# Moving index loads, a bias load, softmax masking and destination scaling between queues and engines of a two-layer graph kernel

## The chip, the cores and the metric

The kernel runs on one core of a Trainium2 chip. The metric is device time in microseconds (us): the median of the runs shown. Engines are named as in the profile: PE (TensorE), PEld (its weight loads), DVE (VectorE), ACT (ScalarE), POOL (GpSimd), SP (SyncE, which here only issues DMAs). A `q` behind a name marks an engine's queue issuing a DMA.

## The reference

There are 100,000 nodes of 64 features and 25,000 edges sorted by destination.

```python
h = relu(layernorm(x))                         # node rows
# layer 0
msg   = relu(h[src] + edge_attr @ W_edge) + 1e-7
exp_s = exp(msg - segment_max(msg, dst)[dst])
alpha = exp_s / (segment_sum(exp_s, dst)[dst] + 1e-16)
agg   = segment_sum(msg * alpha, dst)
z     = (agg + h) @ W1
z     = (z - mean(z)) * rsqrt(var(z) + 1e-5) * gamma + beta   # statistics over all nodes
x     = x + relu(z) @ W2
# layer 1
h     = relu(layernorm(x))
neigh = segment_sum(h[src], dst) / count(dst)
out   = x + relu(concat(h, neigh) @ W + b)
```

## The kernel before, in words

Node rows are worked in 49 chunks of 2048 rows (`NODES`, 16 tiles of 128 rows each). Edges are padded and laid out as two halves, and worked in 14 chunks of 14 tiles (`EC = 14`, `ET = 14`, 896 columns on 128 partitions). Each engine has one instruction stream, written out by hand, and engines meet only at semaphores. A helper `run(e, part, step, lag)` calls `step` for each chunk number c; in it `at(0)` is chunk c, `at(-1)` the one before, and so on. So an operation placed under `at(-2)` works on a chunk two steps late. `lag` says how many extra steps are run at the end.

The stages, in order:

1. **Index stage.** DVE fills three buffers (L1102). SP loads the edge indices with 11 DMAs (L478 to L490). DVE turns them into floats and marks where segments end (L1103 to L1117), PE transposes them (L701), DVE writes the tables `src_idx`, `dst_idx`, `put_idx`, `seg_end` (L1121, L1122) and the flags `goes_on8` (L1128). POOL's first gather waits for `idx_made`, PE's node loop for all eight tables.
2. **First node pass** (`NODES`, `first_nodes`): layer norm of each chunk. DVE does row sum (L1143), square sum (L1155), centring (L1148), reciprocal (L1160), scaling with relu (L1181); ACT does squares and root; PE does products and transposes; SP loads x (L496) into four buffers and stores the result. Among these, SP's `weights()` loads the weights and last the bias (L512), and `keep_flags()` waits for the flags, stores them (L519), waits until they have landed, and loads them back for all partitions (L523). x loads of chunk 4 and later stand behind it on SP.
3. **Source stage** (`SOURCES`): layer norm of gathered source rows, and messages.
4. **Softmax stage** (`EDGES`, `soften`). After a reverse scan for the maximum, DVE's step is `argument(c)`, `end_rows(c-3)`, `running_sums(c-1)`, `newton(c-2)`, `aggregated(c-2)`. ACT's step is `exponent(c)`, `inverse(c-1)`; `inverse` is a logarithm (L1004) and an exponential (L1006), both in PSUM, each after a load of its activation table. PE transposes the aggregate (L780). `end_rows` (L1301) multiplies the transposed aggregate by `seg_end`, so that only the last edge of a segment carries it.
5. **Destination stage** (`DESTS`): layer norm of gathered destination rows. DVE's step c is row sum(c), square sum(c-1), centre(c), `invert(c-1)`, `norm(c-1)`, `gram_input(c-1)` (L1334), `sum_dest(c-1)` (L1341). SP's step (`dest_io`) is `load_dest(c)` (L596), then `store_dest(c-2)` (L618):

```python
def store_dest(ch):
    e.wait_ge(dest_summed, ch.c + 1)      # sum_dest(ch) on DVE
    ...
def dest_io(at):
    if at(0) and not early(at(0)):
        load_dest(at(0))                  # into xb[c % 2]
    if at(-2):
        store_dest(at(-2))
```

Chunks 0 and 1 are loaded early. Steps 12 to 15 of SP also issue the first loads of the second node pass (L607, L608).
6. **Statistics.** From the Gram matrix DVE, PE and ACT work out the batch norm's scale and shift (L1362 to L1399, `bn_ready`). Between these stand the steps of the segment counts (L1366 to L1391); PE then fills two PSUM banks with the bias (L842, `o_opened`), for which ACT's second pass waits.
7. **Second node pass** (`second` over `NODES`), then **second edge pass** (`second` over `SECONDS`): hidden product (L810), activation (L1041), second product (L853), residual (L1445), layer norm, output. PE's `first_product` of half 1 waits for DVE's `first_residual` of half 0, as both use one bank.

POOL runs beside all this: gathers of source and destination rows (L412), scatter of the aggregate (L438, waits for `agg_rows`), gather of the aggregate (L412), scatter of the final destination rows (L455). SP writes 50 pieces of zeros for the scatter (L577) behind the first two destination loads.

Of the kernel before, what the change touches and what calls it, by code (L numbers as in the profile page):

```python
# [34 lines left out]
P = 128  # L35
# [67 lines left out]
def build(nc, x, src, dst, edge_attr, w_edge, w1, gamma, beta, w2, w_out, b_out, out):  # L103
# [43 lines left out]
    with ExitStack() as ctx:  # L147
# [9 lines left out]
        def sem4(name):  # L157
# [112 lines left out]
        ea_turned, ea_copied, msg_made, run_made, edges_set, v_made = \  # L270
            (sem(n) for n in ("ea_turned", "ea_copied", "msg_made", "run_made", "edges_set", "v_made"))
# [192 lines left out]
        def _(e):  # L464
# [9 lines left out]
            e.wait_ge(raw_filled, 3)  # L474
            last = HT - 1
            full = last * P
            for buf, ap in ((raw[0], src), (raw[1], dst)):
                e.dma_start(buf[0:HT, 0:P], ap[0:HALF].rearrange("(t p) -> t p", p=P)).then_inc(raw_in, 16)  # L478
                e.dma_start(buf[0:last, P:2 * P], ap[HALF:HALF + full].rearrange("(t p) -> t p", p=P))\
                    .then_inc(raw_in, 16)  # L480
                e.dma_start(buf[last:HT, P:P + TAIL], ap[HALF + full:E].rearrange("(t p) -> t p", t=1))\
                    .then_inc(raw_in, 16)
            e.dma_start(raw[2][0:last, 0:P], dst[1:1 + full].rearrange("(t p) -> t p", p=P)).then_inc(raw_in, 16)
            e.dma_start(raw[2][last:HT, 0:P - 1], dst[1 + full:HALF].rearrange("(t p) -> t p", t=1))\
                .then_inc(raw_in, 16)
            e.dma_start(raw[2][0:last, P:2 * P], dst[HALF - 1:HALF - 1 + full].rearrange("(t p) -> t p", p=P))\
                .then_inc(raw_in, 16)
            e.dma_start(raw[2][last:HT, P:P + TAIL + 1], dst[HALF - 1 + full:E].rearrange("(t p) -> t p", t=1))\
                .then_inc(raw_in, 16)
            e.dma_start(border_raw[:, :], dst[HALF - 1:HALF + 1].rearrange("(o p) -> o p", o=1).to_broadcast([P, 2]))\  # L490
                .then_inc(raw_in, 16)

# [9 lines left out]
            def weights():  # L502
                e.wait_ge(const_made, CONSTS)
                for m, w in ((we_blk, w_edge), (wa_blk, w_out[0:D, :]), (wb_blk, w_out[D:2 * D, :])):
# [7 lines left out]
                e.dma_start(bias_sb[:, :].rearrange("p (t d) -> p t d", d=D),  # L512
                            b_out.rearrange("(a t d) -> a t d", a=1, t=1).to_broadcast([P, 8, D]))\
                    .then_inc(bias_in, 16)
# [85 lines left out]
            with e.Fori(0, ZEROS) as i:  # L600
                zero(i)
            e.wait_ge(agg_made, EC)
# [92 lines left out]
        def _(e):  # L695
# [8 lines left out]
            e.matmul(psum[0:HT, 4, 0:P], flip[0:HT, 0:HT], flt[4][0:HT, P:2 * P], start=True, stop=True)\  # L704
# [80 lines left out]


# [41 lines left out]
            e.wait_ge(cnt_step, 4)  # L828
            e.transpose(ps_t[1][0:2, 0:HT], row_ends[0:HT, :], ident[0:HT, 0:HT])
            e.transpose(ps_t[1][0:2, P:P + HT], row_open[0:HT, :], ident[0:HT, 0:HT]).then_inc(cnt_turned, 1)  # L830
# [3 lines left out]
            e.matmul(ps_o[:, 0:1], gram_w[:, :], ones_col[:, :], start=True, stop=True).then_inc(stat_ps, 1)  # L834
            e.matmul(ps_t[0][:, 0:1], w1_dup[:, :], sum_c, start=True, stop=True).then_inc(stat_ps, 1)
            e.wait_ge(cnt_step, 7)
            e.transpose(ps_t[1][0:HT, 2 * P:2 * P + 2], carry_row[:, 0:HT], ident[0:2, 0:2]).then_inc(cnt_carried, 1)
            e.wait_ge(bn_ready, 1)
            e.wait_ge(bias_in, 16)
            e.wait_ge(cnt_step, 8)  # L840
            for bank in (ps_o, ps_t[1]):
                mm = e.matmul(bank[:, :], ident[:, :], bias_sb[:, :], start=True, stop=True)  # L842
            mm.then_inc(o_opened, 1)


# [47 lines left out]
            def second(at):  # L893
# [40 lines left out]
        def _(e):  # L934
            e.wait_ge(const_made, CONSTS)
# [79 lines left out]
            run_flat(EDGES, soften, lag=1)  # L1015
# [83 lines left out]
        def _(e):  # L1099
# [3 lines left out]
            e.wait_ge(raw_in, 16 * 11)  # L1103
            for n in range(3):
                e.tensor_copy(flt[n][0:HT, 0:P], raw[n][0:HT, 0:P]).then_inc(idx_step, 1)
                e.tensor_copy(flt[n][0:HT, P:2 * P], raw[n][0:HT, P:2 * P][:, ::-1]).then_inc(idx_step, 1)
            e.wait_ge(idx_step, 6)
            e.tensor_scalar(flt[3][0:HT, :], flt[1][0:HT, :], float(N - 1), None, ALU.min).then_inc(idx_step, 1)
            e.tensor_tensor(flt[4][0:HT, :], flt[1][0:HT, :], flt[2][0:HT, :], ALU.not_equal)\
                .then_inc(idx_step, 1)  # L1110
            e.wait_ge(idx_step, 8)
            e.scalar_tensor_tensor(out=flt[5][0:HT, :], in0=flt[1][0:HT, :], scalar=-float(N),
                                   in1=flt[4][0:HT, :], op0=ALU.add, op1=ALU.mult).then_inc(idx_step, 1)
            e.wait_ge(idx_step, 9)
            e.tensor_scalar(flt[5][0:HT, :], flt[5][0:HT, :], float(N), None, ALU.add).then_inc(idx_step, 1)
            e.wait_ge(idx_step, 10)
            e.tensor_scalar(flt[2][0:HT, :], flt[5][0:HT, :], float(N), None, ALU.is_lt).then_inc(idx_float, 1)  # L1117
            e.wait_ge(idx_turned, 1)
            for n, to in enumerate((src_idx, dst_idx, put_idx, seg_end)):
                v = to[:, :].rearrange("p (j a) -> p a j", a=2)  # L1120
                e.tensor_copy(v[:, 0, :], psum[:, n, 0:HT]).then_inc(idx_made, 1)  # L1121
                e.tensor_copy(v[:, 1, :], psum[:, n, HT:2 * HT][:, ::-1]).then_inc(idx_made, 1)  # L1122
            e.wait_ge(flipped, 1)
            e.tensor_scalar(goes_on[0:HT, 0, :], flt[4][0:HT, 0:P], -1.0, 1.0, ALU.mult, ALU.add).then_inc(flags_made, 1)
            e.tensor_scalar(goes_on[0:HT, 1, :], psum[0:HT, 4, 0:P], -1.0, 1.0, ALU.mult, ALU.add)\
                .then_inc(flags_made, 1)
# [178 lines left out]
            def soften(at):  # L1305
# [4 lines left out]
                if done:  # L1310
                    end_rows(done)
# [242 lines left out]
```

## Time and profile before

| what | value |
|---|---|
| runs | 1443.18, 1444.91, 1453.4 us; median 1444.91 |
| profiled execution | 1454.93 us, of which span 1453.2 us |
| PE, PEld busy | 1006.7 us (69%), 817.2 us (56%) |
| DVE busy | 1175.6 us (81%) |
| ACT busy | 771.3 us (53%) |
| POOL busy | 991.6 us (68%) |
| DMA | 277.56 MB, mean 191 GB/s |
| mean granted TensorE clock | 0.849 |

The span runs from the first to the last instruction; the execution's own time is 1.7 us more. Shares are averages over stages that have different limits, so the stage tells more than the total. The stages in the trace: index work to 21.9 us, first node pass to about 260, sources to about 367, reverse scan to 397, softmax to 568.3, destinations to 666.8, statistics to 675.8, second node pass to about 1110, second edge pass to the end.

### The profile page before, as it was taken

How to read it: one execution, taken by the hardware profiler on the slowest of the kernel's cores; microseconds unless marked ns; L12 is line 12 of the kernel's file. 1: busy time of each engine (PE TensorE's matmuls, PEld its weight loads, DVE VectorE, ACT ScalarE, POOL GpSimd, SP SyncE). 2: the span in 40 equal slices, each digit the busy share in tenths (PEclk: the TensorE clock that was granted, in tenths of full speed). 3: DMA queues.
4: the chain of work that ended last, by engine and by line, in shares of the span. 5: the costliest groups of instructions: out<-in, count | busy, mean ns of one | idle time of the engine just before them, and what ended most of it. 6: DMA issues, size and time to landing. Idle time of an engine off the chain costs nothing. (4 is left out here: it accounts for less than half of the span.)

```text
span 1453.2 us, 22712 instructions
## 1 busy us (share of the span) xinstructions
PE 1006.7 (69%) x6779; PEld 817.2 (56%) x6779; DVE 1175.6 (81%) x1320; ACT 771.3 (53%) x1769; POOL 991.6 (68%) x1052
## 2 busy tenths in 40 slices
PE   1566666676001112457999999999997899889971
PEld 1556665554001112444787787787886677776761
DVE  3799999688998887985788888888887587888780
ACT  2688888555044443111566666666665455555540
POOL 4777777677877777777777777777720066766675
PEclk9799999899555555755799999999999898998995
DMA  2888887987992112554456676667764355454520
GB/s 75 264 280 286 276 287 270 275 238 212 381 409 84 51 50 65 156 179 147 138 197 203 207 235 237 226 224 238 235 224 136 123 161 160 146 168 147 163 73 16
DMA packets 148045, 277.56 MB, mean 191 GB/s; under 512 B 51448, under 2 KB 81502, under 8 KB 147870
## 3 DMA queue, kind: packets, MB, share of 16 engines
q1 hardware_dynamic: 113278, 227.11, 46.1%
q0 software_dynamic: 34720, 49.90, 12.4%
q8 instruction: 20, 0.33, 0.1%
q14 instruction: 27, 0.22, 0.1%
HBM read 156.48 MB, written 121.97 MB: 192 GB/s over the span
## 5 line engine op out<-in xcount | busy, mean ns | idle before, releaser
L853 PEld LDWEIGHTS psum<-w_sb,yb 128*128 128x128 f32 x2352 | 284.7, 198 | 79.1 <-issue 70.8
L455 POOL DMA_INDIRECT out_dram<-reg_m,put_idx x196 | 195.0, 995 | 180.3 <-issue 158.2
L853 PE MATMUL psum<-w_sb,yb 128*128 128x64 f32 x2352 | 297.5, 281 | 16.3 <-DVE x1b L1445 15.6
L1041 ACT ACTIVATE yb<-psum,vecs 128x1024 f32<-128x1024 f32 (+1 forms) x154 | 179.4, 1165 | 127.8 <-PE psum L810 123.1
L412 POOL DMA_INDIRECT gb<-in_x_dram,dst_idx x196 | 199.7, 1019 | 62.0 <-issue 62.0
L438 POOL DMA_INDIRECT agg_tab<-reg_m,put_idx x196 | 196.4, 1002 | 62.4 <-issue 62.4
L412 POOL DMA_INDIRECT gb<-in_x_dram,src_idx x196 | 185.9, 949 | 74.0 <-issue 59.5
L412 POOL DMA_INDIRECT gb<-agg_tab,src_idx x196 | 185.8, 948 | 62.4 <-issue 59.4
L713 PE MATMUL psum<-hb 128*128 128x129 f32 x784 | 107.1, 292 | 91.7 <-DVE hb L1181 91.7
L713 PEld LDWEIGHTS psum<-hb 128*128 128x128 f32 x784 | 97.7, 202 | 102.9 <-DVE hb L1181 90.9
L882 PE MATMUL psum<-wa_blk,h1t 128*128 128x128 f32 x980 | 153.1, 288 | 0.2 <-ACT h1t L1048 0.2
L882 PEld LDWEIGHTS psum<-wa_blk,h1t 128*128 128x128 f32 x980 | 129.2, 197 | 37.1 <-ACT h1t L1048 35.6
L780 PE MATMUL psum<-ident,yb 128*128 128x128 f32 x98 | 24.6, 428 | 168.3 <-DVE yb L1295 168.3
L810 PE MATMUL psum<-reg_a,w_dup 64*128 64x512 f32 x392 | 115.8, 668 | 1.4 <-ACT yb L1041 1.4
L780 PEld LDWEIGHTS psum<-ident,yb 128*128 128x128 f32 x98 | 19.0, 222 | 173.2 <-DVE yb L1295 120.4
L943 ACT ACTIVATE sq<-xc 128x64 f32<-128x64 f32 x392 | 94.4, 242 | 36.0 <-DVE xc L1148 36.0
L1459 DVE TENSOR_REDUCE st<-sq 128x16 f32<-128x1024 f32 (+1 forms) x77 | 89.7, 1165 | 28.9 <-ACT sq L1060 28.9
L1181 DVE SCALAR_TENSOR_TENSOR hb<-xc,psum 128x1024 f32<-128x1024 f32 (+1 forms) x77 | 90.1, 1171 | 9.3 <-DVE psum L1160 3.2
L1445 DVE TENSOR_TENSOR reg_a<-psum,reg_a 128x512 f32<-128x512 f32 x98 | 67.3, 687 | 36.3 <-PE psum L853 36.2
L1470 DVE SCALAR_TENSOR_TENSOR hb<-xc,psum 128x1024 f32<-128x1024 f32 (+1 forms) x77 | 90.3, 1173 | 7.4
L945 ACT ACTIVATE sq<-xc 128x512 f32<-128x512 f32 (+1 forms) x77 | 56.7, 736 | 54.4 <-DVE xc L1148 54.4
L1060 ACT ACTIVATE sq<-xc 128x1024 f32<-128x1024 f32 (+1 forms) x77 | 78.1, 1015 | 13.5 <-DVE xc L1453 10.2
(185 smaller groups left out, 2118.0 us busy)
## 6 DMA issues: line engine op xcount, KB each, us to landing
reg_a<-in_x_dram SPq DMA_DIRECT2D x98, 512.0 KB, 6.0
ht_node<-reg_m SPq DMA_DIRECT2D x49, 512.0 KB, 3.2
reg_a<-ht_node SPq DMA_DIRECT2D x49, 512.0 KB, 5.1
agg_tab<-zeros SPq DMA_DIRECT2D x50, 500.0 KB, 10.7
out_dram<-reg_a SPq DMA_DIRECT2D x48, 512.0 KB, 3.0
xb<-x_src SPq DMA_DIRECT2D x28, 448.0 KB, 3.6
xb<-x_dst SPq DMA_DIRECT2D x28, 448.0 KB, 3.5
x_src<-gb POOLq DMA_DIRECT2D x14, 448.0 KB
```

The lines of the kernel that those rows point to most:

```text
L412: e.indirect_dma_start(gb[c % 2][:, t * D:(t + 1) * D], None, table, bass.IndirectOffsetOnAxis(ap=idx[:, tile_cols(c, t)], axis=0),).then_ ...
L438: e.indirect_dma_start(agg_tab, bass.IndirectOffsetOnAxis(ap=put_idx[:, tile_cols(c, t)], axis=0), reg_m[:, c * W + t * D:c * W + (t + 1) ...
L455: e.indirect_dma_start(out, bass.IndirectOffsetOnAxis(ap=put_idx[:, tile_cols(c, t)], axis=0), dest_x1[c % 4][:, t * D:(t + 1) * D], None, ...
L713: e.matmul(ps_g[:, 0:P + 1], hb[ch.s][:, j, 0:P], hb[ch.s][:, j, :], start=(first and j == 0), stop=False, skip_group_check=True)
L810: mm = e.matmul(ps_z[:, a, 0:n * P], w1_dup[a * D:(a + 1) * D, :], h[a * D:(a + 1) * D, :], start=True, stop=True)
L853: mm = e.matmul(w_bank(ch, u)[:, (2 * j + a) * D:(2 * j + a + 1) * D], yb[u][:, (a * 4 + j) * P:(a * 4 + j + 1) * P], w2_sb[:, :], start=T ...
L882: mm = e.matmul(o, h1t[u][:, j * P:(j + 1) * P], wa_blk[:, :], start=False, stop=(j == n - 1), skip_group_check=True)
L943: e.activation(sq[:, t * D:(t + 1) * D], xc[ch.s][:, t * D:(t + 1) * D], ACT.Square, accum_out=st[ch.s][:, 1, t:t + 1])
L1041: e.activation(yb[u][:, :].rearrange("p (a q) -> p a q", a=2)[:, :, 0:n * P], ps_z[:, :, 0:n * P], ACT.Relu, bias=shift_c, scale=scale_c). ...
L1181: e.scalar_tensor_tensor(out=hb[ch.s][:, 0:ch.pairs, 0:P], in0=pair_rows(xc[ch.s], ch), scalar=0.0, in1=across(ch, ps_rstd), op0=ALU.max, ...
L1459: e.tensor_reduce(st[ch.s][:, 1, 0:ch.tiles], tile_rows(sq, ch), AX.X, ALU.add).then_inc(l_ssq, 1)
L1470: e.scalar_tensor_tensor(out=hb[ch.s][:, 0:ch.pairs, 0:P], in0=pair_rows(xc[ch.s], ch), scalar=0.0, in1=across(ch, ps_rstd2), op0=ALU.max, ...
```

## The change

- The 11 index loads are issued by ACT rather than SP, before ACT's wait for the constants.
- DVE's index work is split into three functions and put inside the first node pass: `index_numbers` in step 1, `index_tables` in step 2, `index_flags` in step 3, each before that step's row sum. Step 0 (row sum and centring of chunk 0) now comes before them.
- The bias load moves from `weights()` to behind the zeros; PE's bias products (`o_opened`) move from behind the statistics to behind the softmax stage.
- `end_rows` moves from DVE to ACT: one multiply of 896 columns becomes 14 `Copy` activations of 64 columns with a per-partition scale. ACT's logarithm now writes to `xc` and comes ahead of the next chunk's exponential.
- In the destination stage `norm` (scaling with relu) moves from DVE to ACT: one instruction of 896 columns becomes 14 `Relu` activations of 64 columns with a scale. `gram_input` and `sum_dest` on DVE go from one step late to two steps late. SP's `dest_io` is as it was.
- The count steps move behind `bn_ready` on DVE; their transposes on PE move into step 1 of the second node pass (`turn_counts`).

```diff
@@ sync
-            e.wait_ge(raw_filled, 3)
-            (11 index loads)
@@ weights()
-                e.dma_start(bias_sb[:, :]...).then_inc(bias_in, 16)
@@ behind the zeros
             with e.Fori(0, ZEROS) as i:
                 zero(i)
+            e.dma_start(bias_sb[:, :]...).then_inc(bias_in, 16)
@@ tensor, behind run(e, EDGES, turn_agg, lead=2)
+            e.wait_ge(bias_in, 16)
+            e.wait_ge(agg_made, EC)
+            e.wait_ge(agg_rows, EC)
+            for bank in (ps_o, ps_t[1]):
+                mm = e.matmul(bank[:, :], ident[:, :], bias_sb[:, :], start=True, stop=True)
+            mm.then_inc(o_opened, 1)
@@ tensor, statistics
-            e.wait_ge(cnt_step, 4)
-            e.transpose(ps_t[1][0:2, 0:HT], row_ends...)
-            e.transpose(ps_t[1][0:2, P:P + HT], row_open...).then_inc(cnt_turned, 1)
...
-            e.wait_ge(cnt_step, 7)
-            e.transpose(ps_t[1][0:HT, 2 * P:2 * P + 2], carry_row...).then_inc(cnt_carried, 1)
             e.wait_ge(bn_ready, 1)
-            e.wait_ge(bias_in, 16)
-            e.wait_ge(cnt_step, 8)
-            (the bias products)
+            def turn_counts():
+                (the three transposes with their waits, into ps_t1[0])
@@ tensor, second()
                     hidden_product(now, 0)
+                if now and now.part is NODES and old is None and ago:
+                    turn_counts()
                 if ago:
                     first_product(ago, 1)
@@ scalar
+            e.wait_ge(raw_filled, 3)
+            (11 index loads)
             e.wait_ge(const_made, CONSTS)
...
-            def inverse(ch, last):
+            def logarithm(ch, last):
                 e.wait_ge(e_summed, ch.c + 1)
                 if last:
                     e.wait_ge(sums_linked, 2)
+                e.activation(xc[ch.s][:, 0:W], reg_m[:, cols(ch)], ACT.Ln, bias=soft_eps).then_inc(inv_guess, 1)
+            def inverse(ch):
                 wait_past(e, agg_made, ch.c)
-                e.activation(ps_inv, reg_m[:, cols(ch)], ACT.Ln, bias=soft_eps).then_inc(inv_guess, 1)
                 e.wait_ge(inv_guess, ch.c * 2 + 1)
-                e.activation(ps_inv, ps_inv, ACT.Exp, scale=-1.0).then_inc(inv_guess, 1)
+                e.activation(ps_inv, xc[ch.s][:, 0:W], ACT.Exp, scale=-1.0).then_inc(inv_guess, 1)
+            def end_rows(ch):
+                e.wait_ge(agg_turned, ch.c + 1)
+                for t in range(ET):
+                    at = ch.c * ET + t
+                    act = e.activation(reg_m[:, at * D:(at + 1) * D], ps_agg[:, t * D:(t + 1) * D], ACT.Copy,
+                                       scale=seg_end[:, at:at + 1])
+                act.then_inc(agg_rows, 1)
             def soften(at):
+                if at(-1):
+                    logarithm(at(-1), last=at(0) is None)
                 if at(0):
                     exponent(at(0))
                 if at(-1):
-                    inverse(at(-1), last=at(0) is None)
+                    inverse(at(-1))
+                if at(-2):
+                    end_rows(at(-2))
+            def scale_dest(ch):
+                e.wait_ge(ln_rstd, ch.g + 1)
+                e.wait_ge(h_out[ch.s], (ch.w + EC // 2) * 16)
+                for t in range(ET):
+                    act = e.activation(hb[ch.s][:, t // 2, (t % 2) * D:(t % 2 + 1) * D],
+                                       xc[ch.s][:, t * D:(t + 1) * D], ACT.Relu, scale=st[ch.s][:, 3, t:t + 1])
+                act.then_inc(dest_h, 1)
             def first_dests(at):
                 (root(c-1), square(c) as before)
+                if at(-1):
+                    scale_dest(at(-1))
@@ vector, first_nodes()
+                if ago and at(-2) is None:
+                    index_numbers()
+                if at(-2) and at(-3) is None:
+                    index_tables()
+                if at(-3) and at(-4) is None:
+                    index_flags()
                 if now:
                     row_sum(now)
@@ vector, soften()
-                if done:
-                    end_rows(done)
@@ vector, first_dests()
-                now, ago = at(0), at(-1)
+                now, ago, old = at(0), at(-1), at(-2)
                 if now:
                     row_sum(now)
                 if ago:
                     square_sum(ago)
                 if now:
+                    wait_past(e, dest_h, now.c - 1)
                     centre(now)
                 if ago:
-                    invert(ago)
-                    norm(ago)
-                    gram_input(ago)
-                    sum_dest(ago)
-            run(e, DESTS, first_dests, lag=1)
+                    invert_dest(ago)
+                if old:
+                    gram_input(old)
+                    sum_dest(old)
+            run(e, DESTS, first_dests, lag=2)
@@ vector, statistics: the count steps now stand behind the line that increments bn_ready
```

## Rows read from the trace of the kernel before

**Rows 1.** Windows by stage: PE, PEld, DVE, ACT, POOL busy, clock, DMA share, GB/s.

```profile
52.70:260.50 207.80, 135.96 (x1080) 125.57 (x1080) 194.97 (x229) 168.71 (x903) 158.75 (x172) 0.97 0.84 282
...
397.30:568.30 171.00, 25.70 (x102) 19.98 (x102) 146.67 (x116) 76.89 (x71) 130.11 (x138) 0.50 0.38 137
568.30:666.80 98.50, 46.45 (x200) 42.00 (x200) 90.40 (x100) 18.88 (x29) 76.40 (x73) 0.64 0.55 166
```

**Rows 2.** Timeline, one destination step: start, duration, engine, line, idle before and releaser.

```profile
589.18 1.09 DVE L1341 TENSOR_TENSOR hb<-hb,reg_m 128x896 f32<-128x896 f32 x1
590.19 1.09 DVE L1143 TENSOR_REDUCE psum<-xb 128x14 f32<-128x896 f32 x1
590.47 0.59 SPq L618 DMA_DIRECT2D h_dst<-hb  x1
591.41 0.35 SPq L596 DMA_DIRECT2D xb<-x_dst  x1
...
593.55 1.09 DVE L1181 SCALAR_TENSOR_TENSOR hb<-xc,psum 128x896 f32<-128x896 f32 x1
594.95 1.09 DVE L1334 SCALAR_TENSOR_TENSOR x1b<-hb,reg_m 128x896 f32<-128x896 f32 x1 [0.32 <-DVE hb L1181]
...
597.09 1.08 DVE L1143 TENSOR_REDUCE psum<-xb 128x14 f32<-128x896 f32 x1
```

**Rows 3.** Issue to landing of L596, 568 to 650 us (the line's own view).

```profile
DMA to landing us min/median/max: 4.1/4.3/6.2
```

**Rows 4.** Timeline, load and row sum of the last destination chunk.

```profile
647.79 0.42 SPq L596 DMA_DIRECT2D xb<-x_dst  x1
...
653.97 1.10 DVE L1143 TENSOR_REDUCE psum<-xb 128x14 f32<-128x896 f32 x1 [1.65 <-DMA xb<-x_dst]
```

**Rows 5.** Groups of instructions: count, busy us, mean ns, idle before them, releaser.

```profile
L1301 DVE TENSOR_TENSOR reg_m<-psum,seg_end 128x896 f32 (+1 forms) x14 | 15.3, 1092 | 16.5 <-PE psum L780 16.5
L943 ACT ACTIVATE sq<-xc 128x64 f32<-128x64 f32 x392 | 94.4, 242 | 36.0 <-DVE xc L1148 36.0
```

**Rows 6.** Timeline, one softmax step.

```profile
449.86 1.15 DVE L1252 TENSOR_TENSOR reg_m<-reg_a,reg_m  x1
...
450.03 1.28 ACT L1004 ACT_TABLE_LOAD   x1 [2.35 <-DVE yb L1295]
...
452.35 1.28 ACT L1006 ACT_TABLE_LOAD   x1
...
458.62 0.92 ACT L996 ACTIVATE psum<-reg_m 128x896 f32<-128x896 f32 x1 [4.07 <-DVE reg_a L1267]
...
461.82 1.08 DVE L1252 TENSOR_TENSOR reg_m<-reg_a,reg_m  x1
```

**Rows 7.** Timeline of the index stage and of the first node chunks.

```profile
15.28 0.23 DVE L1105 CAST reg_m<-reg_m 98x128 f32<-98x128 int32 x1 [13.50 <-DMA border_raw<-in_dst_dram]
...
21.79 10.34 SPq L519 DMA_DIRECT2D same_tab<-goes_on  x2
...
21.94 1.21 DVE L1143 TENSOR_REDUCE psum<-reg_a 128x16 f32<-128x1024 f32 x1
...
41.96 0.39 SPq L496 DMA_DIRECT2D reg_a<-in_x_dram  x1
...
52.68 1.23 DVE L1143 TENSOR_REDUCE psum<-reg_a 128x16 f32<-128x1024 f32 x1 [6.90 <-DMA reg_a<-in_x_dram]
```

**Rows 8.** DMA issues: the bias load, its size and its time to landing.

```profile
bias_sb<-in_L_gnn_b_dram SPq DMA_DIRECT2D x1, 256.0 KB, 16.3
```

**Rows 9.** Timeline, from the statistics into the second node pass.

```profile
675.79 1.21 ACT L1041 ACTIVATE yb<-psum,vecs 128x1024 f32<-128x1024 f32 x1 [4.70 <-PE psum L842]
...
682.96 0.69 DVE L1445 TENSOR_TENSOR reg_a<-psum,reg_a 128x512 f32<-128x512 f32 x1 [7.90 <-PE psum L853]
...
684.77 3.67 PE L853 MATMUL psum<-w_sb,yb 128*128 128x64 f32 x16
```

**Rows 10.** Timeline, POOL's last store of the gathered aggregate.

```profile
1066.08 0.58 POOL L419 DMA_DIRECT2D agg_src<-gb  x1 [2.51 <-DMA gb<-agg_tab,src_idx]
```

More of the change, by code:

```diff
@@ L703, in _ @@
             mm.then_inc(idx_turned, 1)
-            e.matmul(psum[0:HT, 4, 0:P], flip[0:HT, 0:HT], flt[4][0:HT, P:2 * P], start=True, stop=True)\
+            e.matmul(psum[0:HT, 5, 0:P], flip[0:HT, 0:HT], flt[4][0:HT, P:2 * P], start=True, stop=True)\
                 .then_inc(flipped, 1)
@@ L934, in _ @@
         def _(e):
+            e.wait_ge(raw_filled, 3)
+            last = HT - 1
+            full = last * P
+            for buf, ap in ((raw[0], src), (raw[1], dst)):
+                e.dma_start(buf[0:HT, 0:P], ap[0:HALF].rearrange("(t p) -> t p", p=P)).then_inc(raw_in, 16)
+                e.dma_start(buf[0:last, P:2 * P], ap[HALF:HALF + full].rearrange("(t p) -> t p", p=P))\
+                    .then_inc(raw_in, 16)
+                e.dma_start(buf[last:HT, P:P + TAIL], ap[HALF + full:E].rearrange("(t p) -> t p", t=1))\
+                    .then_inc(raw_in, 16)
+            e.dma_start(raw[2][0:last, 0:P], dst[1:1 + full].rearrange("(t p) -> t p", p=P)).then_inc(raw_in, 16)
+            e.dma_start(raw[2][last:HT, 0:P - 1], dst[1 + full:HALF].rearrange("(t p) -> t p", t=1))\
+                .then_inc(raw_in, 16)
+            e.dma_start(raw[2][0:last, P:2 * P], dst[HALF - 1:HALF - 1 + full].rearrange("(t p) -> t p", p=P))\
+                .then_inc(raw_in, 16)
+            e.dma_start(raw[2][last:HT, P:P + TAIL + 1], dst[HALF - 1 + full:E].rearrange("(t p) -> t p", t=1))\
+                .then_inc(raw_in, 16)
+            e.dma_start(border_raw[:, :], dst[HALF - 1:HALF + 1].rearrange("(o p) -> o p", o=1).to_broadcast([P, 2]))\
+                .then_inc(raw_in, 16)
             e.wait_ge(const_made, CONSTS)
@@ L1102, in _ @@
                 e.memset(raw[n], pad).then_inc(raw_filled, 1)
[L1103 to L1110, printed above, removed]
@@ L1296, in aggregated @@
                                        in1=reg_a[:, cols(ch)], op0=ALU.mult, op1=ALU.mult).then_inc(agg_made, 1)
-            def end_rows(ch):
-                e.wait_ge(agg_turned, ch.c + 1)
-                end = seg_end[:, ds(ch.c * ET, ET)].unsqueeze(2).to_broadcast([P, ET, D])
-                e.tensor_tensor(reg_m[:, cols(ch)].rearrange("p (t d) -> p t d", d=D),
-                                ps_agg[:, 0:W].rearrange("p (t d) -> p t d", d=D),
-                                end, ALU.mult).then_inc(agg_rows, 1)
             def soften(at):
-                now, ago, old, done = at(0), at(-1), at(-2), at(-3)
+                now, ago, old = at(0), at(-1), at(-2)
                 if now:
                     argument(now)
-                if done:
-                    end_rows(done)
                 if ago:
@@ L1316, in soften @@
                     aggregated(old, last=ago is None)
-            run(e, EDGES, soften, lag=3)
+            run(e, EDGES, soften, lag=2)
             for s in range(2):
@@ L1335, in gram_input, with invert_dest @@
                                        in1=agg_pairs(ch), op0=ALU.mult, op1=ALU.add).then_inc(v_made, 1)
+            def invert_dest(ch):
+                e.wait_ge(ln_std, ch.g + 1)
+                e.reciprocal(st[ch.s][:, 3, 0:ch.tiles], st[ch.s][:, 2, 0:ch.tiles]).then_inc(ln_rstd, 1)
             def sum_dest(ch):
@@ L1343, in first_dests @@
             def first_dests(at):
-                now, ago = at(0), at(-1)
+                now, ago, old = at(0), at(-1), at(-2)
                 if now:
```

144 lines of the change are left out of this document (69 added, 75 removed).

## The prediction

> **What bounds the kernel now.** I read the windows by stage first, then the groups of instructions, then the timeline of one step of every stage that the diff touches. The windows show DVE busy 146.7 of 171.0 us in the softmax and 90.4 of 98.5 us in the destination stage, ACT 76.9 and 18.9 us [rows 1]. So in both DVE sets the pace, ACT has room, and taking an instruction off DVE can pay. The reader should look past the busy time, though: each stage's step is a ring of waits, and the question for every moved instruction is who was released by it, and when. That is read in the timelines. POOL is beside the path: its last gathered aggregate is stored at 1066 us [rows 10], the edge pass that reads it starts near 1110. A few us of delay in its first gather cost nothing while that cover of some 40 us stands.
>
> **Softmax.** `end_rows` on DVE is 14 x 1.09 us, and DVE idles 16.5 us before them, waiting for PE's transposes [rows 5]. A step takes 461.82 - 449.86 = 11.96 us [rows 6]. Eleven of the 14 lie in the even part: each gives back about 1.0 us of issue slot and 1.0 of idle, 22 us, and the step becomes 9.9 us. One more near the end gives 2.9 (the last three have idles of about 1.85 us, as 16.5 - 11 x 1.0 shows). The last two give nothing: there ACT's 14 copies stand between the transposes and the wait of DVE for `agg_rows`. At the start the pair of table loads now precedes the second exponential: -1. Gain 24 us, if ACT keeps up. ACT's step: table, logarithm and a gap take 452.35 - 450.03 = 2.32 us; then table 1.28, exponential 0.92 [rows 6], a second exponential of as many columns (0.9), and 14 copies. The nearest row to such a copy is the 64-column square, 242 ns [rows 5]: 3.4 us. Sum 8.8 of 9.9 us. In order: copies end 5.4 us into DVE's step, logarithm 7.7, next exponential 10.0; DVE wants it at 1.1 us into the step after, 11.0. Slack 1.0 us. Bounds of the copy: 0.15 us if activations overlap as closely as the squares and their accumulator reads do (nothing changes, DVE binds); above 0.31 us ACT binds. Gain 24, ends 0 and 27.
>
> The Trainium skill (ScalarE: Activation LUTs, What ACT_TABLE_LOAD costs) puts a switch of table at a 1283 ns load plus a drain of about 1380 ns, 2.66 us. Two switches by that would be 5.3 us of a step, ACT's step would be 11.5 us, and this part would gain almost nothing. The trace disagrees: load and logarithm together fill the 2.32 us between two loads, with no room for a drain [rows 6].
>
> **Destinations.** DVE loses `norm`: the slot from 593.55 to 594.95 us, with the gaps round it about 1.5 of the 6.9 us of a step [rows 2]. From the row sum to the end of `sum_dest` is then 5.5 us. But `sum_dest(c-2)` moves to the end of DVE's step c, and SP's order is untouched: load(c), store(c-2), load(c+1). The store waits for `sum_dest(c-2)`, so load(c+1) is issued only after the end of DVE's step c, and the next thing on DVE is the row sum of c+1, which needs that load. Before, `sum_dest(c-2)` ended a whole step earlier: at 590.27, the load went out at 591.41, and was wanted at 597.09 [rows 2]. Now that distance is bare: 1.1 us to the issue (1.4 in every other turn of the loop), and 4.3 us to landing [rows 3], 5.6 us together. Step: 5.5 + 5.6 = 11.1 us for 6.9. Ten steps (to chunk 12): the first of them has the shorter unrolled issue, so 10.7 + 9 x 11.1 = 110.6 against 69: +42. For chunk 13 the load stands behind a store and two loads of the second pass: it landed 6.2 us after its issue [rows 4], its issue came 2.4 us after the sum; 5.5 + 8.6 = 14.1 against 8.6: +5.5. The first two chunks are shorter by 2. The tail (`scale_dest` of chunk 13 waits for the store of chunk 11, 14 scalings of 0.24 us follow, then `gram_input` and PE's products) is 3 longer. Sum +48 us: the 98.5 us stage becomes about 147. Bounds: with 4.1 or 6.2 us for each landing, +46 and +69; only if the loads were covered would it be -13. ACT's step (square 1.0, root 0.3, 14 scalings 3.4) is far below either step.
>
> The Trainium skill (DMA: Bandwidth & Descriptors, Anatomy of one DMA) fits a transfer as 2.0 us plus bytes at 436 GB/s, for the path through GpSimd; for 448 KB an estimate of 3.05 us. By it the bare wait would be 4.4 us and the whole change about +6 us. The trace has 4.3 us for this very transfer [rows 3], and the sum goes by that.
>
> **Index stage.** SP no longer waits for the index loads' turn, so chunk 0's row sum can come before 15.3 us, under the wait that was there [rows 7]. The 16.3 us of the bias load [rows 8] leave SP's queue. What counts is chunk 4, whose x load stands behind `keep_flags`: before, flags stored from 21.79 (10.3 us of issue, behind the bias), load issued at 41.96, row sum at 52.68 [rows 7]. Now the flags are later: 15.3 us + 5 us of index work (21.9 - 15.3 = 6.6 [rows 7], part of it a wait for PE that the node work now fills) + two node steps of 4.6 us (207.8 us for 45 chunks [rows 1]) = about 29 to 30. Then the store's landing: between 4.1 us (the shortest landing in [rows 3]) and 18.7 us (as before, to 40.4); I take 5, as what stood in front of it is gone. Then 1.5 + 10.7 us as before [rows 7]: row sum at 46.5 to 47.5. Gain 5 us; ends 8 us lost (18.7 again, or index loads held back by the weight loads that now run beside them) and 8 us won. POOL's first gather starts 3 us later, covered as said. The bias now loads behind the zeros, within the 171 us of the softmax [rows 1], and PE wants it at its end: its 16.3 us are covered; its products lie before the first `gram_input`, 7 us into the destination stage: covered.
>
> **Statistics.** ACT's first activation waited 4.70 us for the bias products [rows 9]; with the count steps off the chain's front another 1 us goes, but a little of that remains in waits: gain 4.9. Against it: DVE must finish all counts before `first_residual(0,0)`, and they now need PE's `turn_counts`, which stands behind PE's hidden product of chunk 1. From the start of that first activation: 9.1 us to `turn_counts`, 1.5 us round trip, 3.3 us of scans and reciprocal (before, DVE did these and the last batch-norm steps between 671.1, where ACT's wait of 4.70 began, and 675.1, where its own of 7.90 began [rows 9]), 0.7 us residual: PE's next product at 14.7 us. Before it started 684.77 - 675.79 = 9.0 us after [rows 9]. Loss 5.7. Net +1; ends -3 and +5, the latter if PE stays at its lower clock level (granted 0.50) for longer after this pause.
>
> **Sum.** -24 + 48 - 5 + 1 = +20 us. The profiled execution took 1454.93 us, so 1475 in its terms. It is 10 us over the median of the runs shown (1444.91), which I take as spread between executions: 1444.9 + 20 = **1465 us**. The work behind (second node pass, edge pass, POOL's last scatter) only shifts. About 1% is what a measurement of this kernel can tell from no change: 1430.5 to 1459.4.
>
> **The rivals.**
> - *Covered loads, faster.* If row sum c+1 did not wait for the load issued behind store(c-2), the stage would pay the 1.5 us per step: -13. Sum -24 - 13 - 5 + 1 = -41, **1404 us**. It decides at a bare wait of 3.8 us: 20 us spread over 11 waits is 1.8 less than 5.6. For it: the last chunk's load is the only one awaited today [rows 4]. Against: the order on SP's queue, and store and load are seen back to back [rows 2]. Chance 0.12.
> - *Shorter wait, nothing to see.* Landing at 3.0 us, with the queue otherwise empty, takes 1.3 from each of 11 waits, 14 in all: +6, **1451 us**. Against: 4.1 us is the shortest seen [rows 3]. Chance 0.14.
> - *ACT becomes the softmax's bound.* If copies and table switches take 3 us more in a step than the rows give (8.8 + 3 = 11.8), the step stays near 11.9 and the 22 us are gone: +42, **1487 us**. It begins to bind at 1.0 us more. Against: no gap behind the loads [rows 6]. Chance 0.10.
> - The forecast: chance 0.64, its own range 1456 to 1477.
>
> **Numbers.** Range 1446 to 1486: it leaves out the covered loads (0.12) and a part of the ACT case. Slower by over 1%: 0.60 of the forecast's 0.64 and the ACT case, 0.70. Within 1%: 0.04 + 0.14 = 0.18. Faster: 0.12.
>
> **What would show it.** In the changed profile: DVE row sums of the destination stage idle about 5.5 us each before them, released by the DMA xb<-x_dst, 11 times; the stage about 147 us; loads issued right behind each store. Softmax steps 9.9 us and no idle of DVE for ACT's exponential; ACT's copies about 0.24 us apart. Chunk 4's row sum at 46 to 48 us. ACT's first L1041-type activation free of the bias wait, and a later PE product in step 1. The prediction is wrong if the row sums do not wait, or if DVE waits for ACT in the softmax.

## The result and the profile after

The changed kernel takes **1473.09 us** (median of 4 runs, 1467.8 to 1473.44), the kernel before 1444.53 us in the same comparison (4 runs, 1443.18 to 1453.4). The ratio is 1.0145, with an interval of 1.0106 to 1.0185: slower by about 21 us, with 15 to 27 as the interval's ends. The medians shown lie further apart, 28.6 us; in a repeat beside 11 runs of the kernel before (below) they lie 18.3 us apart and the ratio is 1.0146. The forecast was 1465 us, slower, with 1446 to 1486 as range. The profiled execution took 1472.78 us (span 1471.1), where the sum had said 1475.

The windows by stage of the changed kernel (PE, PEld, DVE, ACT, POOL busy; clock; DMA share; GB/s) stand against [rows 1]:

```profile
48.10:255.30 207.20, 133.91 (x1080) 123.49 (x1080) 194.94 (x230) 168.32 (x903) 158.43 (x173) 0.98 0.86 281
395.70:537.70 142.00, 25.67 (x102) 19.98 (x102) 129.20 (x101) 117.05 (x265) 104.90 (x112) 0.50 0.42 149
537.70:684.90 147.20, 49.81 (x204) 42.53 (x204) 74.20 (x85) 65.54 (x225) 112.28 (x112) 0.59 0.42 127
```

The node pass is as long as before and starts 4.6 us earlier. The softmax is 25.6 us shorter, taken from its first forward scan to the first destination row sum: 142.0 us for 167.6 (the window of [rows 1] opens 3.4 us ahead of that scan). The destination stage has 16 us less of work on DVE and is 48.7 us longer: 147.2 for 98.5. The idle time says where it went. First the row sum's own view (total, times), then the waits of DVE (total, times, longest), both of the changed kernel:

```profile
L1181 DVE TENSOR_REDUCE psum<-xb x14: 1084/1094/1095, 537.7 to 668.2; 128x14 f32<-128x896 f32 x14
its engine sat idle before it (us, times) until:
  DMA xb<-x_dst: 64.5, 11
```

```profile
DVE psum L1181 <- DMA xb<-x_dst: 64.5, 11, 8.7
DVE psum L1181 <- ACT reg_m L1023: 4.9, 1, 4.9
```

One step in the timeline (start, duration, engine, line, idle before and its releaser), to be read beside [rows 2]:

```profile
556.79 1.09 DVE L1181 TENSOR_REDUCE psum<-xb 128x14 f32<-128x896 f32 x1 [6.05 <-DMA xb<-x_dst]
...
560.76 3.44 ACT L1045 ACTIVATE hb<-xc,st 128x64 f32<-128x64 f32 x14
560.99 1.09 DVE L1380 TENSOR_TENSOR hb<-hb,reg_m 128x896 f32<-128x896 f32 x1
...
562.11 0.55 SPq L598 DMA_DIRECT2D h_dst<-hb  x1
563.19 0.35 SPq L574 DMA_DIRECT2D xb<-x_dst  x1
...
568.75 1.09 DVE L1181 TENSOR_REDUCE psum<-xb 128x14 f32<-128x896 f32 x1 [6.67 <-DMA xb<-x_dst]
```

`sum_dest` ends at 562.08, the store of that chunk goes out at 562.11, and only behind it, at 563.19, the load of the next chunk, whose row sum is the next thing DVE has to do. Nothing is on DVE from 562.08 to 568.75. ACT's 14 scalings, 0.24 us apart, end at 564.2, inside this gap.

The softmax step on ACT:

```profile
442.51 2.98 ACT L1023 ACTIVATE reg_m<-psum,seg_end 128x64 f32<-128x64 f32 x14 [0.90 <-PE psum L760]
445.51 1.28 ACT L1010 ACT_TABLE_LOAD   x1
446.81 1.04 ACT L1010 ACTIVATE xc<-reg_m,vecs 128x896 f32<-128x896 f32 x1
447.87 1.28 ACT L1003 ACT_TABLE_LOAD   x1
449.16 0.92 ACT L1003 ACTIVATE psum<-reg_m 128x896 f32<-128x896 f32 x1
```

and the two ends of that step on DVE:

```profile
440.58 1.08 DVE L1296 TENSOR_TENSOR reg_m<-reg_a,reg_m  x1
...
450.37 1.08 DVE L1296 TENSOR_TENSOR reg_m<-reg_a,reg_m  x1
451.37 2.07 DVE L1303 TENSOR_TENSOR_SCAN reg_m<-same,reg_m,psum 128x896 f32 x1
```

A step is 9.79 us, for 11.96 in [rows 6]. The exponential ends at 450.08 and DVE's scan takes it at 451.37: 1.3 us to spare, so ACT doesn't bind. In the statistics and the first steps of the second node pass the bias wait of [rows 9] is gone, and a wait for the counts has come:

```profile
689.68 1.21 ACT L1075 ACTIVATE yb<-psum,vecs 128x1024 f32<-128x1024 f32 x1 [0.81 <-DVE vecs L1423]
...
698.65 0.33 PE L826 MATMUL psum<-ident,links 98*2 98x98 f32 x1
...
703.79 0.63 DVE L1486 TENSOR_TENSOR reg_a<-psum,reg_a 128x512 f32<-128x512 f32 x1
704.56 1.73 PE L839 MATMUL psum<-w_sb,yb 128*128 128x64 f32 x7 [4.46 <-DVE reg_a L1486]
```

L1486 is the first residual, which DVE reaches only behind the counts. At the start of the kernel: the first index cast, store and load of the flags, and the row sum of chunk 4, for 52.68 in [rows 7].

```profile
20.83 0.23 DVE L1140 CAST reg_m<-reg_m 98x128 f32<-98x128 int32 x1 [14.14 <-DMA border_raw<-in_dst_dram]
...
34.08 0.78 SPq L497 DMA_DIRECT2D same_tab<-goes_on  x2
36.40 1.10 SPq L501 DMA_DIRECT2D same<-same_tab  x2
...
48.13 1.23 DVE L1181 TENSOR_REDUCE psum<-reg_a 128x16 f32<-128x1024 f32 x1 [9.55 <-DMA reg_a<-in_x_dram]
```

### The profile page after: what moved, and what is told of

The parts are those of the page before. It is cut to its first block and busy times, and to the rows that moved or that the text cites. A ratio compares the mean times of both kernels' runs of the same rounds, so it can differ in the third digit from the quotient of the medians.

```text
span 1471.1 us, 23077 instructions
## 1 busy us (share of the span) xinstructions
PE 999.2 (68%) x6779; PEld 808.4 (55%) x6779; DVE 1144.1 (78%) x1292; ACT 860.3 (58%) x2161; POOL 989.7 (67%) x1052
## 5 line engine op out<-in xcount | busy, mean ns | idle before, releaser
L839 PE MATMUL psum<-w_sb,yb 128*128 128x64 f32 x2352 | 297.6, 281 | 20.5 <-DVE x1b L1486 15.3
L693 PE MATMUL psum<-hb 128*128 128x129 f32 x784 | 103.9, 287 | 85.0 <-DVE hb L1219 81.5
L693 PEld LDWEIGHTS psum<-hb 128*128 128x128 f32 x784 | 94.6, 196 | 96.3 <-DVE hb L1219 92.4
L1500 DVE TENSOR_REDUCE st<-sq 128x16 f32<-128x1024 f32 (+1 forms) x77 | 89.7, 1165 | 29.9 <-ACT sq L1094 29.9
L807 PE MATMUL psum<-x1b,reg_m 128*128 128x129 f32 x196 | 45.0, 418 | 97.2 <-DVE x1b L1369 97.2
L807 PEld LDWEIGHTS psum<-x1b,reg_m 128*128 128x128 f32 x196 | 41.1, 317 | 103.0 <-DVE x1b L1369 103.0
L1511 DVE SCALAR_TENSOR_TENSOR hb<-xc,psum 128x1024 f32<-128x1024 f32 (+1 forms) x77 | 90.3, 1173 | 7.4
L1486 DVE TENSOR_TENSOR reg_a<-psum,reg_a 128x512 f32<-128x512 f32 x98 | 67.2, 686 | 27.1 <-PE psum L839 27.0
L1181 DVE TENSOR_REDUCE psum<-xb 128x14 f32<-128x896 f32 x28 | 30.6, 1091 | 72.1 <-DMA xb<-x_dst 64.5
```

What stands on the lines that cost most here:

```text
L693: e.matmul(ps_g[:, 0:P + 1], hb[ch.s][:, j, 0:P], hb[ch.s][:, j, :], start=(first and j == 0), stop=False, skip_group_check=True)
L807: mm = e.matmul(ps_g[:, 0:P + 1], reg_m[:, ch.c * W + j * P:ch.c * W + (j + 1) * P], vb[ch.s][:, j, :], start=False, stop=False, skip_grou ...
L839: mm = e.matmul(w_bank(ch, u)[:, (2 * j + a) * D:(2 * j + a + 1) * D], yb[u][:, (a * 4 + j) * P:(a * 4 + j + 1) * P], w2_sb[:, :], start=T ...
L1500: e.tensor_reduce(st[ch.s][:, 1, 0:ch.tiles], tile_rows(sq, ch), AX.X, ALU.add).then_inc(l_ssq, 1)
L1511: e.scalar_tensor_tensor(out=hb[ch.s][:, 0:ch.pairs, 0:P], in0=pair_rows(xc[ch.s], ch), scalar=0.0, in1=across(ch, ps_rstd2), op0=ALU.max, ...
```

## The experiments

Times in a comparison are medians; stage lengths come from the one profiled execution of each kernel.

**The kernel before, again** (no edit).

> The kernel before, unchanged, for one more look. Its first profiled execution took 1454.93 us against a median of 1444.5 us, while the changed kernel's took 1472.78 against 1473.09. The trace pair gives +18 us, the medians +28.5. Theory A: executions of the kernel before differ by some 10 us, and this one, if it takes about 1444 us, shows in which stage the 10 us lie. Rival: the trace pair is right and the stages add up the same in every execution; then no stage differs by more than 2 us from the first trace.

Measured: 1449.01 us, span 1447.3, against the 1453.2 of the profile shown before. Of the 5.9 us between them 3.1 lie in the source stage (140.2 and 137.1 us), 1.5 in the second node pass (474.0 and 472.5, from ACT's first activation) and 1.6 in the second edge pass (303.4 and 301.9, from its first row sum); softmax (167.6 both) and destinations (98.5 and 98.9) agree. The softmax stretch repeats to 0.05 us in either form over the runs that leave it alone, and this kernel's destination stage to 0.4 us. Where DVE waits for bare loads the stage repeats less well: 147.2 and 145.0 us in two executions of the changed kernel. So judge an edit by its stage rather than by a single execution's total.

**Store one step later.** The changed kernel with one edit on SP:

```diff
-                if at(-2):
-                    store_dest(at(-2))
+                if at(-3):
+                    store_dest(at(-3))
-            run(e, DESTS, dest_io, lag=2, lead=2)
+            run(e, DESTS, dest_io, lag=3, lead=2)
```

> The changed kernel with one edit: on SP's queue the store of a destination chunk comes three steps late rather than two, so the load of chunk c+1 is issued before DVE's step c ends. Theory (bare load behind the store): the 11 waits of 5.5 us and one of 8.7 before the row sums go, a step falls from 11 to 5.6 us, the stage from 147 us to 85 to 92, the kernel to 1412 to 1420 us, faster than both. Rival (ScalarE's 14 scalings or the store's landing set the step): DVE waits in centring or for the scaled rows in place of the row sum, steps of 8 us or more, 1445 us or more.

Measured: **1416.29 us**, ratio 0.9768 (0.9746 to 0.9789). The stage is 89.7 us, and steps are 5.5 us:

```profile
563.15 1.09 DVE L1380 TENSOR_TENSOR hb<-hb,reg_m 128x896 f32<-128x896 f32 x1
564.20 1.09 DVE L1181 TENSOR_REDUCE psum<-xb 128x14 f32<-128x896 f32 x1
...
566.47 1.09 DVE L1186 SCALAR_TENSOR_TENSOR xc<-psum,xb 128x896 f32<-128x896 f32 x1 [0.19 <-ACT hb L1045]
```

```profile
564.44 0.58 SPq L598 DMA_DIRECT2D h_dst<-hb  x1
565.37 0.35 SPq L574 DMA_DIRECT2D xb<-x_dst  x1
...
576.40 0.35 SPq L574 DMA_DIRECT2D xb<-x_dst  x1
```

The store at 564.44 is again released by the `sum_dest` that has just ended (563.15 and 1.09 us). But the load behind it is now that of the chunk after the one whose row sum begins at 564.20: it goes out 1.2 us into the step before the one that needs it. DVE's row sums waited for the load 3 times, 5.4 us together, rather than 11 times and 64.5, and 4.4 of the 5.4 are before the last chunk, whose load stands behind two loads of the second pass. The whole loss of the stage, 48.7 us, and 8.8 us more came back by an edit that touches no engine's work. What is late next is small: centring waits 0.2 us here for ACT's scalings (8 such waits, 3.7 us together). The load is close to binding too: issued at 565.37, and with this run's median of 4.3 us to landing, it is there at about 569.7 us by estimate, just when a step of 5.5 us wants it.

**The destination part alone**, on the kernel before (`norm` to ACT, `gram_input` and `sum_dest` two steps late, SP as it was).

> The kernel before with the destination part of the change alone (scaling on ScalarE, Gram input and sum two steps late, SP's order as it was). Theory: +48 us, the stage from 98.5 to 147 us, about 1493 us. If the 10 us between trace pair and medians belong to this part: about 1503. Rival (the parts interact and the loss needs the earlier start too): under 1480.

Measured: 1496.92 us, ratio 1.0325 (1.0298 to 1.0352), so +47 us; the stage 143.4 us, with 61.9 us of idle before the row sums, all for DMA xb<-x_dst. Nothing else of the change is needed for the loss.

**All but the destination part.**

```diff
-                if old:
-                    gram_input(old)
-                    sum_dest(old)
+                if ago:
+                    invert(ago)
+                    norm(ago)
+                    gram_input(ago)
+                    sum_dest(ago)
```

(and ACT without `scale_dest`.)

> The changed kernel with the destination part undone. Theory: index part -5, softmax -25, statistics and counts +2: 28 us under the kernel before by its trace, so 1416 us by the medians if the 10 us belong to the destination part, and about 1426 if they belong to the rest (1473 less 48). Rival (gains overlap with POOL's gathers or are given back in the second pass): 1435 or more.

Measured: 1424.48 us, ratio 0.9827 (0.98 to 0.9853), -25 us; the destination stage 98.7. The two halves add up: 47 - 25 = +22, and the whole change measured +21.

**The changed kernel again**, beside these.

> The changed kernel, unchanged, timed beside the kernel before on one chip. The stages of one trace of each sum to +20 us (index -5, softmax -26, destinations +49, statistics and counts +2), while the medians gave +28.5 and the traces' spans +18. Executions of the kernel before differ in the source stage (137 or 140 us) and in the second edge pass (300 or 302). Theory: the difference is +20 to +25 us, the rest was which executions were drawn. Rival (something outside the stages costs 8 us more): +28 again.

Measured: 1471.03 us against 1452.76, ratio 1.0146 (1.0112 to 1.018); the stage 145.0 us.

**Late alone.** The kernel before with `norm` left on DVE, and only `gram_input` and `sum_dest` two steps late.

```diff
                 if ago:
                     invert(ago)
                     norm(ago)
-                    gram_input(ago)
-                    sum_dest(ago)
+                if old:
+                    gram_input(old)
+                    sum_dest(old)
```

> The kernel before with one edit on DVE: Gram input and sum of a destination chunk come two steps late rather than one; scaling stays on DVE, and SP's order is as it was. Theory (the lateness of the sum, not ScalarE's scaling, makes the loss): the same bare wait of 5.5 us before 11 row sums, and DVE still has the scaling, so a step goes from 6.9 to about 12.5 us, the stage from 98.6 to about 160 us, +62 us. Rival (the loss comes with the scalings on ScalarE, through h_out or dest_h): no more than +10 us.

Measured: 1514.54 us, ratio 1.0414 (1.0367 to 1.0461), the stage 159.3 us. The step's end, SP's view and then DVE's:

```profile
603.08 0.59 SPq L618 DMA_DIRECT2D h_dst<-hb  x1
604.02 0.35 SPq L596 DMA_DIRECT2D xb<-x_dst  x1
```

```profile
601.79 1.09 DVE L1341 TENSOR_TENSOR hb<-hb,reg_m 128x896 f32<-128x896 f32 x1
608.24 1.09 DVE L1143 TENSOR_REDUCE psum<-xb 128x14 f32<-128x896 f32 x1 [5.36 <-DMA xb<-x_dst]
```

DVE waited for the load 11 times, 61.8 us together. So the lateness by itself costs 60.8 us, and the scaling on ACT does not make the loss: with it the stage is 12 to 16 us shorter (147.2 or 143.4), about the 15 us of 14 slots of 1.09 us that DVE no longer has.

**Counts turned first.** On the kernel with the later store, PE's `turn_counts()` stands ahead of the second node pass rather than in its step 1.

```diff
-                if now and now.part is NODES and old is None and ago:
-                    turn_counts()
...
+            turn_counts()
             run(e, NODES, second, lag=2, lead=1, unroll=4)
```

> The kernel with the later store (1416 us), and PE's count transposes put directly behind the wait for the batch norm's scale, before the second node pass. Theory: DVE has its counts done 6 us after bn_ready, its first residual comes about 8 us rather than 14 us after ACT's first activation, PE's hidden product starts 1 to 2 us later: 4 us gained, 1412 us. Rival (what PE waits for the counts it loses again): the first residual no earlier than 13 us after, same time.

Measured: **1410.77 us**, ratio 0.9711 (0.9674 to 0.9749). The first residual is 8.35 us behind the start of ACT's first activation, rather than 13.85:

```profile
633.53 0.32 PE L826 MATMUL psum<-ident,links 98*2 98x98 f32 x1 [3.12 <-DVE carry_row L1434]
...
634.91 2.08 PE L797 MATMUL psum<-reg_a,w_dup 64*128 64x512 f32 x4
636.92 3.67 PE L839 MATMUL psum<-w_sb,yb 128*128 128x64 f32 x16
```

That is 5.5 us at the residual. The prediction had put its price, 5.7, on PE's product behind it, which starts 10.15 us behind that activation rather than 14.6: 4.5 us. The residual is still 1.2 us later than the 7.17 us of the kernel before, as PE's hidden product of chunk 1 now waits for the three small transposes. In the times the ratios differ by 0.0057 and their intervals just overlap, so the place shows it and the totals hardly do.

**Weights later.** On that kernel, `weights()` behind `load_node` of step 3 and a wait for the index loads, to see if the weight loads slow those.

> As the kernel with the counts first, and SP loads the weights only once the 11 index loads have landed, behind the x loads of chunks 2 and 3. In the changed kernel the index loads landed at 20.8 us instead of 15.3, beside the weight loads. Theory (weight loads and x loads beside them slow the index loads): they land at 15 to 17 us, chunk 4's row sum comes at 43 to 45 us rather than 48 to 50, 4 us gained. Rival (ScalarE's queue is slower in issuing them by itself): 19 us or later, nothing gained.

Measured: 1411.69 us, ratio 0.9738 (0.9696 to 0.9781), no different. The index loads had landed at 19.6 us rather than 21.1, so sharing with the weights is 1.5 us of the lateness, not 5. Chunk 4's row sum came at 47.56 us rather than 49.23, which the totals can't show.

**Index loads on SP again.** On the kernel with the counts first; DVE's index work stays inside the node pass.

> This is e6_counts_first with one edit: the 11 index loads stand on SP again, ahead of the x loads, as in the kernel before; DVE's index work stays inside the node pass. Theory 'ScalarE's queue is what makes them late' (they landed at 20.8 us from ACT's queue, at 15.3 us from SP's): they land at about 15.3 us again, but the x load of chunk 0 is now issued behind them at about 12 us, so DVE's first row sum moves from 4.2 us to about 14.5 us; index numbers, one step behind it, start near 19 us and not near 21, and the row sum of chunk 4 comes at 46 to 49 us, about where it was (48 to 49). Rival 'the loads are late because they share the DMA engines with the x loads': on SP they go ahead of the x loads, so this kernel would look the same there, but e7 (weights kept away, 19.6 us) says how little of the lateness that is. If moving the loads to ACT was worth what the index part gained, the row sum of chunk 4 comes at 52 to 53 us, as before, and the time rises by some 4 us. The time is expected within 3 us of e6 (1410.77).

Measured: 1408.36 us, ratio 0.9705 (0.9655 to 0.9754). Chunk 4's row sum came at 47.02 us, where it came at 49.23 with the loads on ACT's queue. The first row sum is 12 us later (16.15), and it costs nothing:

```profile
16.15 1.23 DVE L1181 TENSOR_REDUCE psum<-reg_a 128x16 f32<-128x1024 f32 x1 [14.37 <-DMA reg_a<-in_x_dram]
...
18.55 0.22 DVE L1140 CAST reg_m<-reg_m 98x128 f32<-98x128 int32 x1
...
47.02 1.23 DVE L1181 TENSOR_REDUCE psum<-reg_a 128x16 f32<-128x1024 f32 x1 [10.40 <-DMA reg_a<-in_x_dram]
```

So the move to ACT's queue earned nothing of the 5 us; at chunk 4 it cost 2.2 us. (The six executions with the changed kernel's index part have this row sum between 48.1 and 50.0 us, so read the 2.2 as 1 to 3.) The totals (1408.36 and 1410.77) can't tell the two apart.

**Bias early again.** On that kernel, the bias load back behind the weight loads, ahead of the second pair of x loads.

> This is e8_index_on_sp with the bias load back behind the weight loads, ahead of the second x load, as in the kernel before. There the flags' store was issued from 21.79 us, over 10.3 us, and the load behind it only at 40.4 us; in e8 the store was issued at 32.1, in 0.8 us, and the load behind it at 34.7. Theory 'the bias load in front of the flags is what the index part gained from': the bias load is issued near 19 us and lands near 36, the flags' store at 32.1 us lands behind it, near 38 to 41 us, and chunk 4's row sum comes at 51 to 54 us rather than 47.0; the time rises by 4 to 6 us on e8 (1408.36), to 1412 to 1415. Rival 'what the store waited for in the kernel before was the weight and x loads, which are done by 32 us whatever the bias does': store and load are 2.6 us apart again, the row sum is at 47 and the time at 1408.

Measured: 1415.8 us, ratio 0.9809 (0.975 to 0.9869). Chunk 4's row sum comes at 56.60 us, 9.6 later, and the source stage starts 8.4 us later. The total rises by 7 us by the medians and by 15 by the ratios, which the intervals leave open. But the way is neither of the two expected. Store and load of the flags are 2.1 us apart: the store is issued at 42.17 us, when the bias has long landed, and meets nothing. It is issued that late because the x load behind the bias in the queue came late:

```profile
19.14 0.43 SPq L512 DMA_DIRECT2D bias_sb<-in_L_gnn_b_dram  x1
19.61 1.05 SPq L496 DMA_DIRECT2D reg_a<-in_x_dram  x2
42.17 0.78 SPq L518 DMA_DIRECT2D same_tab<-goes_on  x2
44.29 1.10 SPq L522 DMA_DIRECT2D same<-same_tab  x2
```

```profile
37.11 1.23 DVE L1181 TENSOR_REDUCE psum<-reg_a 128x16 f32<-128x1024 f32 x1 [10.09 <-DMA reg_a<-in_x_dram]
...
56.60 1.23 DVE L1181 TENSOR_REDUCE psum<-reg_a 128x16 f32<-128x1024 f32 x1 [9.94 <-DMA reg_a<-in_x_dram]
```

DVE sat idle for 10.09 us before the row sum of chunk 2, which was released by the load issued at 19.61, behind the bias load, which took 16.6 us to land. Without the bias there the same row sum came at 27.08 us and waited for nothing. DVE's flags stand behind that row sum in the interleaved order. The kernel before shows the same hold on its load of 19.81 us:

```profile
36.99 1.23 DVE L1143 TENSOR_REDUCE psum<-reg_a 128x16 f32<-128x1024 f32 x1 [5.39 <-DMA reg_a<-in_x_dram]
```

At chunk 4's row sum the index part then splits like this, from 52.68 us in the kernel before [rows 7]: index work inside the node loop, +3.9 (56.60); bias behind the zeros, -9.6 (47.02); index loads on ACT's queue, +2.2 (49.23, in the kernel with the counts first). At the start of the source stage the three are +0.6, -8.4 and +2.5 us, one execution each. The bias load's move is the gain.

**Masking back on DVE**, on the kernel with the counts first, ACT's new order kept.

> This is e6_counts_first with the masking of the aggregate (end_rows) back on DVE, three steps late as in the kernel before; ACT keeps its new order (logarithm into xc, ahead of the next exponential). Theory 'the masking's slot and its wait on DVE are the softmax's whole gain': the stretch from the first forward scan to the first destination row sum is 167.6 us again, as in the kernel before, rather than 142.0, and the time is 1410.8 + 25.6 = about 1436 us. Rival 'the new order on ACT brought part of the gain, since the wait of DVE for PE's transposes was shortened by it': the stretch is 155 to 163 us, the time 1424 to 1432. The idle before the masking on DVE, 16.5 us in the kernel before, tells: near 16 by the first, under 8 by the second.

Measured: 1434.02 us, ratio 0.9887 (0.984 to 0.9935), 23 us above the kernel it was made from, which stood in another comparison, and 26 above the kernel with the index loads on SP, which stood in this one. The softmax stretch is 167.1 us rather than 142.0. The group on DVE (count, busy us, mean ns, idle before) is that of [rows 5] again:

```profile
L1333 DVE TENSOR_TENSOR reg_m<-psum,seg_end 128x896 f32 (+1 forms) x14 | 15.3, 1092 | 16.6 <-PE psum L760 16.6
```

The new order of logarithm and exponential, by itself, brings 0.5 us. The masking's 14 slots and the waits before them are the other 25.1 us of the 25.6.

## Why the prediction held, and where its steps did not

- **Destinations, +48, measured +48.7** (147.2 us; 145.0 in the repeat). The ring was as read: store(c-2) behind a `sum_dest` that ends a step later, load(c+1) behind that store, row sum c+1 behind that load. The count of waits (11), their size (5.6 us forecast; 64.5 less the last, 8.65, over ten is 5.6) and the last chunk's 8.6 us came as forecast. The ten steps to chunk 12 took 111.2 us (row sums at 543.10 and 654.26), forecast 110.6, and that closeness is in part luck: the first two took 13.7 and 12.0 us, 3.9 more than forecast (DVE's centring waited 2.2 us for ACT's scaling in the first), and the other eight 10.7 each rather than 11.1, 3.3 less. The later store took the loss away, and lateness alone brought it. With the loads covered the stage gained 8.8 us on the kernel before, not the 13 of the prediction's first rival.
- **DMA landing.** The load landed in 4.3 us in the median (3.1 to 6.3). The estimate of 3.05 us from the Trainium skill (DMA: Bandwidth & Descriptors, Anatomy of one DMA), whose fit is for the path through GpSimd, is met only by the shortest; by it the stage would have been 14 us shorter than it is. The choice of the row over the fit was right.
- **Softmax, -24, measured -25.6.** Steps are 9.6 to 9.8 us (9.9 forecast). The copies start 0.20 us apart, not 0.24, which gave 0.4 us to ACT; slack 1.3 for 1.0. The Trainium skill (ScalarE: Activation LUTs, What ACT_TABLE_LOAD costs) adds a drain of about 1380 ns to a 1283 ns load; in the rows above the load follows the copies' end within 0.02 us, lasts 1.28 us, and the logarithm starts 0.02 us behind it. No drain is seen here, and the rival in which copies and table switches make ACT the bound (1487 us) fell. The steady steps gave 2.1 to 2.2 us each, for 2 forecast; that the order on ACT brought only 0.5 us of the whole is shown by the masking put back.
- **Index, -5, measured -5.2 at the end of the node pass and -4.6 at chunk 4.** The number held by two misses that cancelled. I took the index loads as landed at 15.3 us as before; from ACT's queue it was 20.8, and the work on the flags began at 33.3 and their store at 34.1, not at 29 to 30. I took 5 us for the flags' store; it was 2.3 (34.08 to 36.40). And I had put the 18.7 us of the store in the kernel before down to the bias in front of it; the run with the bias early again has a store of 2.1 us, issued when the bias has landed, and shows the bias holding back an x load instead. In the kernel before, the store was issued behind the bias and that x load while both were under way (that x load let its row sum go only at 36.99), so it may well have queued behind them; no run shows it apart, and it stays open.
- **Statistics and counts, +1, measured +2.** ACT's first activation came 4.1 us earlier (4.9 forecast; 4.9 in the repeat). PE's product behind the first residual then starts 14.9 us behind it (689.68 and 704.56), for 9.0: 5.9 us lost, 5.7 forecast. So the repeat gives +1, and this execution +2.
- **The sum.** +20 was forecast in a profiled execution's terms, and the stages give -5.2 - 25.6 + 48.7 + 2 = +20. The profiled executions differ by 17.9 us: from the product behind the first residual to the end this one took 766.5 us, for 768.4. The medians differ by 28.6 and 18.3 us in the two comparisons. The step that missed is the last: I took 10 us off because the profile lay above the median of the runs shown. In the comparisons together the kernel before ran between 1437.6 and 1456.3 us, with medians from 1443.7 to 1452.8, and the changed kernel between 1467.3 and 1476.1; three runs were too few to place its median to 10 us. 1475 would have been the better number.

## What to carry to other kernels

Before making a step on one engine later, follow each semaphore it increments to the queue that waits for it, and read what stands behind that wait in the queue: here a store that was one step too early held back an unrelated load, and cost 57 us until the store's lag on SP was made one step longer. When work leaves the pacing engine, ask at once for the schedule in which the ring stays closed, and try that one; with the later store and counts first the same change is 2.9% faster than the kernel before, not 1.5% slower. A slow load (here the 256 KB bias, 16 to 27 us to land over the runs) is best put behind everything on its queue that somebody is waiting for: moving it was worth 9.6 us at chunk 4 here.

## What the runs showed of the hardware

- The same 11 index loads were issued from 1.81 to 13.87 us by ACT's queue and from 1.80 to 11.69 by SP's. The one-row pieces take longest: 3.05 us of issue on ACT's queue and 2.04 on SP's for the same DMA. On ACT's queue they were issued while SP issued x and weight loads; in the kernel before nothing ran beside them. Which of the two, the queue or the x loads beside it, makes them slower is not shown; the weight loads are 1.5 us of it.
- An x load issued behind the 256 KB bias load on SP's queue landed only after it: DVE sat idle for 10.09 us before chunk 2's row sum with the bias in front, and not at all without.
- Activations of 64 columns with a per-partition scale last 354 ns (the copies) and 333 ns (the scalings) each in the mean, but start 0.20 and 0.24 us apart: a run of 14 takes 3.0 and 3.4 us.
- PE's granted clock in the softmax is 0.50 before and after, the lower of its two levels (1.2 GHz); over the destination stage its mean fell from 0.64 to 0.59, where PE mostly sat idle 7.3 to 8.6 us before a group of 14 products, for 3.2 to 3.7 in the kernel before.
